# Reciprocal rows turned by one transpose, and the order of splits, copies and bias additions at the end of attention

## The edit

The reciprocals of the row sums were four columns per unit, each repeated by a matmul with the identity into 32 rows. Now the reciprocal writes each value 32 times and one transpose turns the 128 columns. Three of the four low parts of the output weights are taken between the last mask additions, the low parts of the first feed-forward weights in another order, and the residual bias additions during the feed-forward steps. In units 10 to 13 one more copy per unit goes from VectorE to ScalarE, and the third output tile gets another bank.

```diff
--- before.py
+++ after.py
@@ -93,7 +93,7 @@
         ("params", [P, io["params"].shape[1]], F32), ("bqs", [P, NG], F32), ("b1s", [P, FT], F32), ("nsin", [P, 2], F32),
         ("stats", [P, NK, 6], F32), ("mom", [P, NK, 2], F32), ("rstd", [P, NK], F32), ("nmr", [P, NK], F32),
         ("stats2", [P, NT, 6], F32), ("mom2", [P, NT, 2], F32), ("rstd2", [P, NT], F32),
-        ("negmax", [P, STEPS], F32), ("half_max", [P, GH], F32), ("rowsum", [P, 2, GH], F32), ("rinv", [P, 2, GH], F32),
+        ("negmax", [P, STEPS], F32), ("half_max", [P, GH], F32), ("rowsum", [P, 2, GH], F32), ("rinv", [P, 2, GH, DH], F32),
         ("eps", [P, 1], F32), ("poison", [P, NT], F32), ("rbT", [P, P], F32), ("cn", [P, NCN, P], F32),
         ("silu", [P, KT, ADA_W], F32), ("ada_row", [P, 2 * P], F32))}
     tok_i, tim, quo, rem, quo_hi, ang, turn_, trig = (small[n] for n in (
@@ -157,7 +157,7 @@
     ps_s = [nc.alloc_psum_tensor(f"ps_s{j}", [P, CH], F32) for j in range(GH)]
     ps_pT = [nc.alloc_psum_tensor(f"ps_pT{r}", [P, CH], F32) for r in range(2)]
     ps_x, ps_ctx = (nc.alloc_psum_tensor(n, [P, CH], F32) for n in ("ps_x", "ps_ctx"))
-    ps_o = [ps_x, ps_x, ps_pT[0], ps_x]
+    ps_o = [ps_x, ps_x, ps_s[3], ps_x]
     ps_u = [ps_pT[1], ps_ctx, ps_pT[0], ps_x]
 
     sem = nc.alloc_semaphore
@@ -215,7 +215,9 @@
 
     WQ_AT, WK_AT = {4: 2, 12: 3}, {7: 2, 15: 3}
     POOL_WQK_AT = {1: (9, 11), 2: (18, 22), 3: (34, 39)}
-    WO_AT, WO_LOAD_AT = 26, 23
+    WO_AT, WO_LOAD_AT, POOL_WO_AT = 26, 23, 60
+
+    LATE_UNITS = range(UNITS - 6, UNITS - 2)
     FIRST_O = UNITS - NT
     OUTPUT_AT = {2 * FIRST_O + 6: 0, 2 * FIRST_O + 8: 1}
 
@@ -223,7 +225,7 @@
         return ps_ctx[:, P:2 * P] if w < UNITS - 1 else ps_x[:, 0:P]
 
     def on_act(s, half):
-        return half == 0 or s % GH == 1
+        return half == 0 or s % GH == 1 or (s % GH == 3 and s // GH in LATE_UNITS)
 
     def part_of(n, p):
         a, i = divmod(n, PROJ)
@@ -381,21 +383,22 @@
                         low_wk(a)
                 if j == 1 and un >= C_LAG:
                     low_context(un - C_LAG)
+                if 0 <= s - POOL_WO_AT < KT - 1:
+                    low_wo(s - POOL_WO_AT)
             for w in range(UNITS - C_LAG, FIRST_O):
                 low_context(w)
-            for kt in range(KT):
-                low_wo(kt)
+            low_wo(KT - 1)
             low_context(UNITS - 4)
             low_context(UNITS - 3)
             low_w(0)
             low_context(UNITS - 2)
-            low_context(UNITS - 1)
             low_w(1)
             low_w(2)
+            low_context(UNITS - 1)
             low_w(3)
-            pool.wait_ge(h_lo, NT)
             for t in range(NT):
                 pool.wait_ge(hn_done, t + 1)
+                pool.wait_ge(u_lo, 2 + 2 * t)
                 pool.wait_ge(rows_loaded, 16 * 2)
                 pool.tensor_tensor(x2[:, t, :], x2[:, t, :], b2[:], ALU.add).then_inc(x2b_done, 1)
 
@@ -475,9 +478,7 @@
                     wait_if(pe, cn_done, w)
                 else:
                     pe.wait_ge(x2_done, 2)
-                for j in range(GH):
-                    tr = pe.matmul(rb_bank(w)[j * DH:(j + 1) * DH], rinv[:, w % 2, j:j + 1].to_broadcast([P, DH]), ident[:], start=True, stop=True)
-                    tr.then_inc(rb_turned, 1)
+                pe.transpose(rb_bank(w), rinv[:, w % 2].rearrange("p j d -> p (j d)"), ident[:]).then_inc(rb_turned, 1)
 
             def context(w, tiles):
                 a = w // NT
@@ -502,8 +503,7 @@
                 if t == 0:
                     pe.wait_ge(proj_lo, PROJ * NG)
                 elif t == 2:
-                    for half in range(2):
-                        pe.wait_ge(pT_out[half], STEPS)
+                    pe.wait_ge(max_done, STEPS)
                 else:
                     pe.wait_ge(x2_done, t - (t > 2))
                 if t == 3:
@@ -525,6 +525,8 @@
             def turn_h(t):
                 pe.wait_ge(hn_done, t + 1)
                 pe.wait_ge(max_done, STEPS)
+                if t == 3:
+                    pe.wait_ge(x2_done, 3)
                 for kt in range(KT):
                     tr = pe.transpose(ps_s[t][:, kt * P:(kt + 1) * P], hn[:, kt * P:(kt + 1) * P], ident[:])
                 tr.then_inc(hT_ready, 1)
@@ -607,7 +609,7 @@
                     pe.wait_ge(w_lo, f + 1)
                     wait_if(pe, u_done, f - len(ps_u) + 1)
                 if lo == 0 and f < len(ps_u):
-                    pe.wait_ge(*((pT_out[1], STEPS), (cn_done, UNITS), (x2_done, NT - 1), (x2_done, NT))[f])
+                    pe.wait_ge(*((pT_out[1], STEPS), (cn_done, UNITS), (pT_out[0], STEPS), (x2_done, NT))[f])
                 pe.wait_ge(h_lo, hi)
                 for kt in range(KT):
                     for x, y in SPLIT:
@@ -820,8 +822,8 @@
 
             def inverse(w):
                 dve.wait_ge(exp_done, GH * (w + 1))
-                wait_if(dve, rb_turned, GH * (w - 1))
-                dve.reciprocal(rinv[:, w % 2, :], rowsum[:, w % 2, :]).then_inc(rinv_done, 1)
+                wait_if(dve, rb_turned, w - 1)
+                dve.reciprocal(rinv[:, w % 2], rowsum[:, w % 2, :].unsqueeze(2).to_broadcast([P, GH, DH])).then_inc(rinv_done, 1)
 
             def finish_context(w):
                 dve.wait_ge(pv_done, w + 1)
@@ -1057,7 +1059,7 @@
                         copy_out(act, act.copy, s, half)
 
             def rb_out(w):
-                act.wait_ge(rb_turned, GH * (w + 1))
+                act.wait_ge(rb_turned, w + 1)
                 wait_if(act, cn_done, w)
                 act.copy(rbT[:], rb_bank(w)).then_inc(rbT_out, 1)
 
@@ -1122,8 +1124,10 @@
                     if w1 is not None:
                         out_of(GH * w1 + 2)
                     exponential(GH * w0)
+                    if g == HALVES - 1:
+                        out_of(GH * w1 + 3)
                     exponential(GH * w0 + 1)
-                    if w1 is not None:
+                    if w1 is not None and g < HALVES - 1:
                         out_of(GH * w1 + 3)
                 if g in PROJ_AT and PROJ_AT[g][2] == PROJ_MM:
                     high_proj(PROJ_AT[g][0])
@@ -1142,19 +1146,19 @@
             out_of(STEPS - 3)
             root_h(0)
             split_w(0)
+            split_w(1)
             out_of(STEPS - 2)
+            split_w(2)
             high_context(UNITS - 2)
             out_of(STEPS - 1)
             root_h(1)
             rb_out(UNITS - 1)
             affine_h(0)
             high_h(0)
-            split_w(1)
+            split_w(3)
             high_context(UNITS - 1)
             affine_h(1)
             high_h(1)
-            split_w(2)
-            split_w(3)
             root_h(2)
             affine_h(2)
             root_h(3)
```

## The computation

```python
emb = silu(sin_emb(timestep)) @ W_ada + b_ada
scale, shift = split(emb)
x = ln(src) * (1 + scale) + shift
q, k, v = heads(x @ Wq + bq), heads(x @ Wk + bk), heads(x @ Wv + bv)   # 16 heads of 32
scores = q @ k.T / sqrt(32) + attention_bias          # bias: 4 x 16 x 1024 x 1024
probs = softmax(where(src_mask, -inf, scores))
x = x + (probs @ v) @ Wo + bo
h = ln(x) * g2 + beta2
u = h @ W1 + b1                                        # 2048 wide
x = x + (u * sigmoid(1.702 * u)) @ W2 + b2
out = rotate_pairs(x, theta, phi)
```

## Baseline

| what | value |
|---|---|
| measured time of the profiled execution | 342.38 us |
| its span, the slowest core (core 1) | 340.6 us |
| spans of all cores | 334.7 to 340.6 us |
| busy: PE, DVE, ACT, POOL | 318.4, 223.5, 213.8, 176.5 us |
| four low parts of the output weights (POOL, L352), 206.14 us on | 4.92 us |
| one mask addition (POOL, L373), mean | 2149 ns |
| one copy of transposed probabilities (L659): ACT, DVE | 585, 686 ns |
| the wait of PE L513 for DVE probT L659 | 0.5 us |
| the wait of PE L521 for POOL on core 1, core 0, core 6 | 3.0, 0.5, none |
| granted TensorE clock, 208 to 217 us; other stretches from 100 us on | 0.81; 1.00 |

### One profiled run, no edit

One profiled execution on the slowest core, in us unless ns is written; L12 is line 12 of the kernel. 1 busy time (PEld: TensorE's weight loads), 2 busy tenths in 40 slices (PEclk: granted clock), 3 DMA queues, 4 the chain that ended last, 5 costly groups with the idle time before them and its releaser, 6 DMA issues.

```text
span 340.6 us, 7647 instructions; the slowest of 8 cores (334.7 to 340.6 us)
## 1 busy us (share of the span) xinstructions
PE 318.4 (93%) x2966; PEld 247.1 (73%) x2966; DVE 223.5 (66%) x540; ACT 213.8 (63%) x381; POOL 176.5 (52%) x111
## 2 busy tenths in 40 slices
PE   7879999999999999999999996999798999999993
PEld 7646877667777777777766675687697888888872
DVE  5577446677767976778878883454855557564557
ACT  3258754578777988779778994488443545445420
POOL 1006999778888888999878768023641000000000
PEclk9999999999999999999999999899999999999998
DMA  6999970576766977677678991202500342310003
GB/s 131 320 301 282 329 276 0 166 211 180 195 183 184 271 224 203 185 210 211 197 211 222 246 280 50 105 2 64 184 4 13 110 125 68 117 64 0 0 0 123
DMA packets 15443, 53.20 MB, mean 156 GB/s; under 512 B 1968, under 2 KB 1968, under 8 KB 15280
## 3 DMA queue, kind: packets, MB, share of 16 engines
q1 hardware_dynamic: 15408, 52.72, 52.0%
HBM read 51.67 MB, written 1.05 MB: 155 GB/s over the span
## 4 chain that ended last, share of the span: by engine, by line
PE 72%; DVE 8%; DMA 7%; POOL 4%; ACT 4%; issue 3%; SPq 1%; DVEq 0%; ACTq 0%
PE ps_pT L467 15%; PE ps_s L623 10%; PE ps_x L414 8%; PE ps_ctx L496 7%; PE ps_s L458 7%; PE ps_pT L614 6%; DMA wqk_raw<-in_wqk 4%; DMA row<-in_bias 3%; PE ps_ctx L424 3%; PE ps_x L614 3%; PE ps_ctx L614 3%; PE ps_x L424 3%; PE ps_x L521 2%; POOL wv L367 1%; POOL wo L352 1%
## 5 line engine op out<-in xcount | busy, mean ns | idle before, releaser
L373 POOL TENSOR_TENSOR row<-row,maskneg 128x1024 f32<-128x1024 f32 x64 | 136.7, 2149 | 24.7 <-DMA row<-in_bias 22.8
L1051 ACT ACTIVATE row<-row,negmax 128x1024 f32<-128x1024 f32 x64 | 73.6, 1151 | 3.3 <-DVE negmax L818 2.7
L467 PE MATMUL ps_pT<-ident,row 128*128 128x128 f32 x512 | 71.5, 280 | 2.0 <-ACT probT L659 1.3
L467 PEld LDWEIGHTS ps_pT<-ident,row 128*128 128x128 f32 x512 | 54.7, 141 | 19.1 <-issue 14.3
L659 ACT COPY probT<-ps_pT 128x512 f32<-128x512 f32 x80 | 45.1, 585 | 29.3 <-PE ps_pT L467 28.1
L818 DVE CUSTOM_DVE_ANT_0 row<-ps_s,row,half_max 128x512 f32<-128x512 f32 x64 | 44.9, 740 | 20.3 <-PE ps_s L458 20.3
L623 PE MATMUL ps_s<-w_part,u 128*128 128x512 f32 x192 | 46.2, 390 | 1.3 <-DVE u L945 1.3
L814 DVE CUSTOM_DVE_ANT_0 row<-ps_s,row 128x512 f32<-128x512 f32 x64 | 41.4, 685 | 7.3 <-PE ps_s L458 7.3
L623 PEld LDWEIGHTS ps_s<-w_part,u 128*128 128x128 f32 x192 | 35.8, 188 | 9.3 <-DVE u L945 1.9
L414 PE MATMUL ps_x<-xT,wqk 128*128 128x512 f32 x132 | 37.0, 410 | 1.3 <-DVE xT L732 1.1
L496 PE MATMUL ps_ctx<-probT,vst 128*32 128x128 f32 x1024 | 34.4, 275 | 0.3 <-ACT rbT L1062 0.2
(11 more groups left out here) (145 smaller groups left out, 404.6 us busy)
## 6 DMA issues: line engine op xcount, KB each, us to landing
row<-in_bias SPq DMA_DIRECT2D x64, 512.0 KB, 5.0
w_raw<-in_W SPq DMA_DIRECT2D x16, 512.0 KB, 3.3
xin<-in_x SPq DMA_DIRECT2D x4, 512.0 KB, 10.0
ada<-in_W_ada SPq DMA_DIRECT2D x4, 512.0 KB, 11.2
wqk_raw<-in_wqk SPq DMA_DIRECT2D x4, 512.0 KB, 9.1
wv_raw<-in_Wv SPq DMA_DIRECT2D x1, 1024.0 KB, 17.0
wo_raw<-in_Wo SPq DMA_DIRECT2D x4, 256.0 KB, 8.3
out<-out_sb SPq DMA_DIRECT2D x4, 256.0 KB, 2.0
```

The costliest lines, as they stand in the source:

```text
L373: pool.tensor_tensor(row[s % RING][:], row[s % RING][:], maskneg[:, un % NT, :], ALU.add).then_inc(mask_added, 1)
L467: tr = pe.transpose(ps_pT[half][:, m * P:(m + 1) * P], row[s % RING][:, kt * P:(kt + 1) * P], ident[:])
L1051: act.activation(row[s % RING][:], row[s % RING][:], ACT.Exp, scale=-1.0, bias=negmax[:, s:s + 1], accum_out=rowsum[:, un % 2, j:j + 1]).t ...
```

## A guess before measuring

TensorE, busy 19.01 of 20 us in attention, was taken as the bound, so savings in its stream shorten the kernel. Reciprocal 2.5, output-product stop 2.5 and feed-forward waits 2 sum to 7 us: 334.4 us, range 330.5 to 339.

## Timing with the edit

The kernel needs nearly the same time, 0.4% more.

The kernel after the change takes 342.55 us (median of 20 runs, 340.61 to 346.19); the kernel before, run beside it 20 times, 341.0 us. The ratio is 1.004, with a 95% interval of 1.0021 to 1.0059; every ratio in this document leaves out the few executions in which the cores of one die ran slow. So it is a little slower, where 334.4 us was forecast.

What follows compares the result with a forecast made beforehand.

Steps and rivals of the forecast that it cites:

- The reciprocal: Attention: one transpose for four products saves 3.5 us; reciprocal growing from 4 to 128 columns on VectorE leaves 2.5 us gained.
- the transpose's 3.5 us: Attention, TensorE: one transpose in place of four products saves 0.22 us per unit, in sixteen units 3.5 us.
- Room as a share of busy time: Attention: VectorE, busy 16.05 of 20 us, has some room for the reciprocal's growth to 128 columns.
- The stop ahead of the first output product: Passage into feed-forward, slowest core: TensorE's 3.0 us stand costs some 4.8 us; earlier low parts gain 2.5 us.
- The passage to feed-forward: Waits for normalised row (2.1 us) and first activation's low part (1.1 us): 2 us of the 3.2 gained.
- the earlier splits may now hold another row: Passage into feed-forward: the reservation for which only 2 us of the 3.2 us of waits were counted.
- The way to slower that was named: ScalarE's four more copies, held mask additions and a new stop before the first output product: 344 us; slower by over 1% 0.05.

## Review

### Why the prediction was wrong

**The reciprocal (forecast 2.5 us gained, measured 2.8 us lost in attention): the main cause.** The prediction let the reciprocal grow from 4 to 128 columns "on VectorE, which has some room", and took 1 us off the transpose's 3.5 us for it. It never priced the operation: this is the step that failed. On 128 columns it takes 0.942 us, where 4 columns take 0.166 us, sixteen times. With this reciprocal alone put into the kernel before, the four products kept, attention (from the first scores to the start of the last) grew from 162.8 to 168.7 us; with the one transpose as well it was 165.6 us, and after the whole change 165.7 us. So the wide reciprocal costs 5.9 us, where 1 us was counted, and beside it the transpose gives 3.1 us back. In the passage behind attention this part cost another 0.6 us. The part about the transpose was nearly right (3.5 us forecast): what follows it in TensorE's order starts 0.17 us behind it, where it started 0.36 us behind the four products. The proof from the other side: with the change as it is, but the reciprocal narrow and its values repeated by a 0.288 us copy on ScalarE, attention took 162.4 us and the kernel was faster than before, ratio 0.9904 (0.9866 to 0.9942).

The kernel before had no reciprocal near that width, so its trace held no price for it, and the prediction set no bound on one. The slope measured now is (942 - 166) / (128 - 4) = 6.3 ns per column, while an unheld 128-column copy takes 227 ns in all. The trace agrees in that a column of the reciprocal takes several times what one of the copy takes (227 / 128 = 1.8 ns at most), but the measured 6.3 ns decides.

**Room as a share of busy time.** VectorE was busy 16 of 20 us before, and the prediction read the other 4 us as room. VectorE and TensorE hand work to each other: the four maxima free the next scores. The reciprocal stands between the second and the third maximum, so what it adds delays the hand-over, and only the time that VectorE would have waited there can hide it. It adds 16 x (0.942 - 0.166) = 12.4 us to VectorE's work, and 5.9 us of them reached attention: there was room, but for about half. TensorE's wait for the maxima rose from 2.3 us in four waits to 7.5 us in twelve. It was 7.5 us with the four products as with the one transpose, and yet the transpose made attention 3.1 us shorter. So what TensorE saves still counted where it waits for VectorE, as it would if the two engines' work lay in series on one loop; that loop is an argument from these times, not a trace of every link.

**The stop ahead of the first output product (forecast 2.5 us gained on the slowest core).** The prediction had GpSimd take three low parts of the output weights earlier, in gaps between mask additions, so that the low part of a context comes in time for the first output product. It priced the stop at 4.8 us, and rightly: before, attention took 167.5 us on core 1, where TensorE stood 3.0 us, and 162.8 us on an undisturbed core. The stop is gone: no core shows that wait after. That fits the slowest core having lost less (1.55 us between the medians) than an undisturbed one (2.0 us). But the earlier low parts are not shown to be the cause, and two runs leave it open. With the reciprocal part alone, the four low parts still together, no core stood there either: attention is longer, and TensorE comes later than GpSimd. With the reciprocal narrow and the moved copies back, the low parts still early, attention was short again, and three cores stood 0.67 to 2.70 us at the same product; on the one that stood longest GpSimd had no gap from 193.02 to 210.19 us in which an earlier low part could have saved anything. So the longer attention, with the wide reciprocal in it, is enough by itself to remove the stop; that the forecast came true here is partly luck.

**The passage to feed-forward (forecast 2 us gained, measured 0.9 us).** Of two waits of TensorE there, 3.2 us together, 2 us were counted as gained. The wait of 1.1 us for the first activation's low part is gone, as forecast. The other, 2.1 us for the normalised row, became 2.4 us. The prediction named the way itself, that "the earlier splits may now hold another row". Timeline after, core 3 (start us, us, engine, line):

```profile
231.31 4.92 POOL L365 TENSOR_TENSOR w_part<-w_raw,w_part 128x1024 fp32r<-128x1024 f32 x2
...
231.98 1.99 DVE L864 TENSOR_SCALAR hn<-x,mom,rstd 128x512 f32<-128x512 f32 x1
...
233.89 2.88 DVE L869 TENSOR_TENSOR hT<-hfull,hT 128x512 fp32r<-128x512 f32 x1
...
243.51 1.11 PE L531 MATMUL ps_s<-ident,hn 128*128 128x128 f32 x4 [2.40 <-DVE hn L864]
...
244.28 2.82 PE L616 MATMUL ps_pT<-hT,w_part 128*128 128x256 f32 x12
```

The two weight splits on GpSimd now meet the normalised row of the tile before (1.99 us, 0.55 us when free) and the low part behind it (2.88 us, 0.69 us when free). Those delays run down VectorE's order to the third tile, and TensorE stops as long as before. On three of eight cores the granted clock fell after this stop (to 0.83 between 240 and 250 us on core 3, a mean over the levels of 2.4 and 1.2 GHz): the twelve products above took 2.82 us where they took 1.68 us before, and the passage 41.5 us where the other five took 40.0 us. Before, one core of eight lost so.

**The way to slower that was named** (four more copies on ScalarE, mask additions held back) was not the cause. With the narrow reciprocal the moved copies cost 1.0 us of attention; beside the wide one all that was moved cost 0.1 us (165.7 against 165.6 us), perhaps because TensorE stood for VectorE anyway.

### What to carry to other kernels

Before work is widened to save another engine's instructions, price the widened operation from a row of the same operation, and see what stands behind it in its engine's order; a share of busy time doesn't say how much of the idle time lies ahead of a hand-over. Where two engines wait for each other, count a cost on one against a saving on the other: here 5.9 us lost on VectorE outweighed 3.1 us gained on TensorE. When a stop goes away, check with a run that the change made for it is what removed it. Work moved out of one collision between engines should be followed to where it lands.

### What the runs showed that was not expected

- A 0.23 us copy on VectorE, from one place in SBUF to another, was held up to 2.18 us by a mask addition on GpSimd; over 16 copies on core 6 the median was 0.68 us. The wide reciprocal in about the same place was never held: 941 to 953 ns in sixteen on core 3 after, though 13 of the sixteen began inside an operation of GpSimd. The Trainium skill, SBUF — State Buffer, section "SBUF: two separate sides", says that VectorE in a two-port mode, or with two inputs in SBUF, and GpSimd take turns on a port pair for whole instructions. The trace agrees: the copy ended 0.09 us after the mask addition did.
- On three cores of the kernel after (1, 2 and 7) attention took 1.4 us longer than on the quiet ones. The granted clock there was 0.88 to 0.92 between 170 and 180 us, where core 3 kept 1.00; a stop of 1.54 us for the maxima on core 1, longer than any wait for them before (0.8 us), stands in front of it. Core 3 had that stop too and kept its clock, so what decides it stays open. Core 0 lost about as much (1.5 us), with a stop of 1.24 us for which the profile names no releaser.
